# Eight groups' shifted tokens in one buffer, copied during the attention, and scales loaded early in a layer

## The chip, the cores and the metric

The kernel runs on one core of one Trainium2 chip. The metric is the device time of one execution in microseconds (us). The core has five engines with a queue each: PE (TensorE, matmuls), DVE (VectorE), ACT (ScalarE), POOL (GpSimd) and SP (SyncE, which here only issues DMA copies). An engine takes its own queue in order and waits for other engines, or for copies, on semaphores.

## What is computed

A cross attention block is followed by a feed-forward block that is itself a small transformer of six layers. Only the second is touched. Cut to what matters:

```python
def shift_tokens(t):                      # second half of the features comes from the token before
    a, s = jnp.split(t, 2, -1)
    s = jnp.pad(s, ((0, 0), (1, 0), (0, 0)))[:, :-1]
    return jnp.concatenate([a, s], -1)

for i in range(DEPTH):                    # DEPTH = 6; x is 64 sequences x 64 tokens x 128 features
    x = attn_layer(shift_tokens(x), Wqkv[i], q_scale[i], k_scale[i], Wo[i]) + x
    x = ffn_layer(shift_tokens(x), ln_g[i], ln_b[i], W1[i], b1[i], W2[i], b2[i]) + x
```

attn_layer projects to q, k and v (16 heads of 64), normalises q and k, scales them, rotates them, attends within a local window and projects back. ffn_layer normalises each token (mean and variance over its 128 features), multiplies by W1, gates with a gelu, and multiplies by W2.

## The kernel before

The 64 x 64 tokens are 32 tiles of 128 tokens (two sequences a tile, one token a partition). They stay on the chip in xf, with one padding tile at either end. All work is written out by hand for each engine, with semaphores between them; nothing is scheduled by a tool.

**First part.** The cross attention runs over 32 tiles. It uses the buffers wx, wxT (its weights), xpT and xv, which nothing uses afterwards. Its last step for a tile is norm_out (L1039, on DVE), which writes the normed tokens to xf and counts x_out; tile 31's is the last.

**A layer.** Each layer has an attention phase and an MLP phase. On entering a layer POOL splits the attention weights in two parts (wqkv_hi by a cast, L401, wqkv_lo by a subtraction, L403), and PE's first projection waits for that (w_split). The attention phase goes over 64 units, half the heads of a tile each. For a tile SP copies the shifted tokens from xf to xc (shifted_tile, L291: one copy of the unmoved half, L286, and one for each sequence of the moved half, L288, one partition further down). PE transposes xc (transpose_x, L718, with L720 and L721), which counts a_xT; SP waits for that count ahead of the next tile's copy, as xc is one buffer. A unit ends with residual (L1103, DVE), which adds the attention's output to xf and counts a_res. Row 0 of each sequence in the moved half stays zero: POOL clears xc and fxs once at the start.

**The MLP phase** takes the tiles in eight groups of four. For group g SP copies the shifted tokens of four tiles from xf to fxs (shifted_group, L297), a buffer of one group. DVE makes the statistics (stats_tokens: bn_stats L1180, bn_aggr L1184), POOL the reciprocal root (L455, L457), DVE the normed tokens (norm_tokens, L1192, which counts f_xn). PE transposes them (transposed, L867), ACT scales them twice (L590), POOL subtracts to get the lower part fx_lo (L460), PE multiplies by W1 (hidden), ACT and DVE gate (L599, L1201), PE multiplies by W2 (project_out), and DVE adds to xf (add_out, L1207, counts f_res). PE's order is hidden(g), transposed(g + 1), project_out(g); DVE's is norm(g + 1), gate(g), stats(g + 2), add_out(g). Groups 0 and 1 are begun in the last steps of the attention and just behind it.

**SP's order in a layer** sets when copies start: the tile copies; group 0's copy, once fxs is free and its four tiles have their residual; when the attention's last matmuls are done (a_y) the next layer's attention weights (load_attn) and the scales (load_scales, six copies); then, when the last residual is done, groups 1 to 7, each after f_xn of the group ahead of it; at last the next layer's first tiles.

## Time and profile before

| what | value |
|---|---|
| median of 3 runs | 3730.93 us (3730.53 to 3731.66) |
| the profiled execution, its own time | 3727.74 us |
| its span, first to last instruction | 3725.6 us |
| mean granted clock of PE | 0.961 |
| busy share of the span | PE 90%, DVE 82%, POOL 74%, PE's weight loads 74%, ACT 53% |
| DMA queue of SP, share of 16 engines' span | 5.2% |

The profile is of one execution. Busy shares are averages over the cross attention and the twelve phases of the layers. The chain that ended last goes back from the last instruction to what released it, step by step, and so tells which engine was waited for. In a timeline a row has its start in us, its length, engine, line, operation, tile written and tile read, and in brackets the idle time of the engine just ahead of it with what ended that. The granted clock is the share of TensorE's full clock (2.4 GHz) that it ran at; its other level is one half.

### The profile page before, as it was taken

Reading aid. Unit: us, or ns where it says so; the run is one execution under the profiler, and the core shown is the slowest. Engines: PE = TensorE matmul, PEld = TensorE weight load, DVE = VectorE, ACT = ScalarE, POOL = GpSimd, SP = SyncE. Lnnn points to the kernel's source line nnn. Section 1 sums busy time; section 2 is a strip of 40 time slices with the busy share of each in tenths; the row PEclk is TensorE's granted clock in tenths of the full one; section 3 lists DMA queues with packets and bytes.
Section 4 is the critical chain, followed back from the end, with each engine's and each line's share of the span. In section 5 each row is a group of like instructions: output and inputs, shape, how many; then the busy total and the mean of one; then the engine's idle time right before and its main releaser. Section 6 shows DMA issues by size and latency. Waiting matters only on the chain.

```text
span 3725.6 us, 119896 instructions
## 1 busy us (share of the span) xinstructions
PE 3341.5 (90%) x45750; PEld 2753.9 (74%) x45750; DVE 3071.8 (82%) x4961; ACT 1972.9 (53%) x3751; POOL 2756.3 (74%) x1891
## 2 busy tenths in 40 slices
PE   4666999997999997999997999997999997999997
PEld 3555788876788876788876788876788876788876
DVE  4887999985999985999984999984999984999985
ACT  2333566653566653566653566653566653566653
POOL 2334888883888883888883888883888883888882
PEclk8887999999999999999998999999999999999998
DMA  1001000001000001000001000001000001000001
GB/s 39 8 7 32 7 4 5 4 6 49 8 4 5 4 6 46 11 4 5 4 6 46 11 4 5 4 6 45 11 4 5 4 6 46 11 4 5 4 7 43
DMA packets 147822, 50.12 MB, mean 13 GB/s; under 512 B 124828, under 2 KB 146208, under 8 KB 146976
## 3 DMA queue, kind: packets, MB, share of 16 engines
q1 hardware_dynamic: 147744, 48.93, 5.2%
q8 instruction: 67, 1.10, 0.1%
q14 instruction: 11, 0.09, 0.0%
HBM read 21.75 MB, written 2.10 MB: 6 GB/s over the span
## 4 chain that ended last, share of the span: by engine, by line
PE 52%; DVE 16%; ACT 14%; issue 8%; SPq 3%; DMA 3%; POOL 2%; DVEq 1%; ACTq 0%; POOLq 0%
PE banks L623 33%; PE banks L757 9%; PE banks L746 6%; DVE t L1087 6%; ACT prob L536 6%; ACT sq L532 5%; DMA fxs<-xf 3%; ACT sq L528 3%; POOL frs L457 1%; PE banks L677 1%; DVE fst L1180 1%; SPq L288 1%; DVE x_l L994 1%; DVE x_p L1192 1%; PE banks L721 1%
## 5 line engine op out<-in xcount | busy, mean ns | idle before, releaser
L419 POOL TENSOR_TENSOR rinv<-rinv,neghalf 128x16 f32<-128x16 f32 x384 | 1124.1, 2927 | 32.1
L429 POOL TENSOR_TENSOR qk<-t,rinv 128x1024 f32<-128x1024 f32 x384 | 732.1, 1906 | 30.1
L528 ACT ACTIVATE sq<-banks 128x512 f32<-128x512 f32 x384 | 230.1, 599 | 982.5 <-PE banks L623 982.5
L623 PE MATMUL banks<-wqkv_hi,xs_hi 128*128 128x512 f32 (+1 forms) x1536 | 595.7, 388 | 47.7 <-DVE t L1087 20.0
L1072 DVE TENSOR_TENSOR t<-banks,tab 128x1024 f32<-128x1024 f32 x384 | 470.1, 1224 | 140.5 <-ACT sq L532 140.3
L623 PE MATMUL banks<-wqkv_hi,xs_lo 128*128 128x512 f32 (+1 forms) x1536 | 524.1, 341 | 0.1
L623 PE MATMUL banks<-wqkv_lo,xs_hi 128*128 128x512 f32 (+1 forms) x1536 | 523.7, 341 | 0.0
L411 POOL TENSOR_TENSOR sq<-sq 128x512 f32<-128x512 f32 x384 | 493.0, 1284 | 25.1 <-ACT sq L532 18.2
L1078 DVE TENSOR_TENSOR banks<-banks,tab 128x1024 f32<-128x1024 f32 x384 | 469.5, 1223 | 0.2
L1087 DVE TENSOR_TENSOR t<-banks,t 128x1024 f32<-128x1024 f32 x384 | 467.4, 1217 | 1.0
L757 PE MATMUL banks<-ident,qk 128*128 128x128 f32 x3072 | 437.8, 280 | 10.6 <-POOL qk L429 10.6
L541 ACT ACTIVATE qkT<-banks 128x512 f32<-128x512 f32 x768 | 424.1, 621 | 11.9 <-PE banks L757 11.7
L623 PE MATMUL banks<-wcur,oT 128*128 128x128 f32 x3120 | 413.2, 275 | 4.1 <-ACT oT L565 4.1
L757 PEld LDWEIGHTS banks<-ident,qk 128*128 128x128 f32 x3072 | 342.9, 141 | 55.7 <-POOL qk L429 11.9
L623 PEld LDWEIGHTS banks<-wcur,oT 128*128 128x128 f32 x3120 | 379.0, 192 | 5.9 <-ACT oT L565 5.5
L623 PEld LDWEIGHTS banks<-wqkv_hi,xs_hi 128*128 128x128 f32 x1536 | 292.3, 190 | 107.2 <-DVE t L1087 59.7
L623 PEld LDWEIGHTS banks<-wqkv_hi,xs_lo 128*128 128x128 f32 x1536 | 291.6, 190 | 36.4 <-DVE xs_lo L1062 0.8
L623 PEld LDWEIGHTS banks<-wqkv_lo,xs_hi 128*128 128x128 f32 x1536 | 293.6, 191 | 18.2
L746 PE MATMUL banks<-ident,prob 128*128 128x128 f32 x1536 | 254.2, 288 | 37.7 <-ACT prob L536 10.3
L623 PEld LDWEIGHTS banks<-qkT 64*64 64x64 f32 x12288 | 217.6, 136 | 85.9 <-issue 85.9
L1133 DVE TENSOR_TENSOR o<-banks,rl 128x512 f32<-128x512 f32 x384 | 265.5, 691 | 13.2
L1116 DVE TENSOR_TENSOR prob<-banks,negmax 128x512 f32<-128x512 f32 x384 | 265.4, 691 | 13.2
(122 smaller groups left out, 6273.4 us busy)
## 6 DMA issues: line engine op xcount, KB each, us to landing
wcur<-in_L_ffn_Wqkv_dram SPq DMA_DIRECT2D x6, 1536.0 KB, 6.3
xc<-xf SPq DMA_DIRECT2D x193, 32.0 KB
xc<-xf SPq DMA_DIRECT2D x386, 15.8 KB
fxs<-xf SPq DMA_DIRECT2D x48, 128.0 KB
fxs<-xf SPq DMA_DIRECT2D x96, 63.0 KB
wcur<-in_L_ffn_Wo_dram SPq DMA_DIRECT2D x6, 512.0 KB, 7.4
xr<-in_x_dram SPq DMA_DIRECT2D x4, 512.0 KB, 6.2
ctxs<-in_ctx_dram SPq DMA_DIRECT2D x32, 64.0 KB, 1.7
```

Source lines behind the costliest of these rows:

```text
L411: pool.tensor_tensor(sq[:, k, :, :, 0:DH // 2], sq[:, k, :, :, 0:DH // 2], sq[:, k, :, :, DH // 2:DH], ALU.add).then_inc(S("a_fold"), 1)
L419: pool.tensor_tensor(rinv[:, k, :, :], rinv[:, k, :, :], neghalf[:, :].rearrange("p (a b) -> p a b", a=2), ALU.pow).then_inc(S("a_rinv"), 1)
L429: pool.tensor_tensor(qk[:, k, :, :, :], t1[:, k, :, :, :], rinv[:, k, :, :].unsqueeze(3).to_broadcast([P, 2, HH, DH]), ALU.mult).then_inc( ...
L528: act.activation(sq[:, k, 0, :, :], src[:, 0, :].rearrange("p (h d) -> p h d", d=DH), ACT.Square).then_inc(S("a_sq_q"), 1)
L541: act.activation(qkT[:, a, :, :], TB[:, a, :].rearrange("p (r q) -> p r q", q=P), ACT.Copy).then_inc(S("a_qT" if a == 0 else "a_kT"), 1)
L623: return pe.matmul(dst, a, b, start=start, stop=stop, skip_group_check=True)
L746: m = pe.transpose(RB[:, 1, P * r:P * r + P], prob[:, r, :, :].rearrange("p h k -> p (h k)"), ident[:, :])
L757: m = pe.transpose(TB[:, a, P * r:P * r + P], qk[:, k, a, 2 * r:2 * r + 2, :].rearrange("p h d -> p (h d)"), ident[:, :])
L1072: dve.tensor_tensor(dst, pair[:, :, ::-1, :], by, ALU.mult).then_inc(S("a_prod"), 1)
L1078: dve.tensor_tensor(whole, whole, tab[:, 0:2, :, :].rearrange("p a h d -> p (a h d)"), ALU.mult).then_inc(S("a_direct"), 1)
L1087: dve.tensor_tensor(t1[:, k, :, :, :].rearrange("p a h d -> p (a h d)"), src.rearrange("p a n -> p (a n)"), t2[:, k, :, :, :].rearrange("p ...
L1133: dve.tensor_tensor(o[:, :, :, :].rearrange("p r h d -> p h r d"), OUT[:, :, :, 0:DH], rl[:, :, :, :].to_broadcast([P, 2, PAIRS, DH]), ALU ...
```

## The change

fxs gets room for all 32 tiles. To make that room it lies over the cross attention's xpT, xv, wx and wxT, as views of one buffer called wide; in the lists below fxs therefore reads as wide. SP issues the copy of group g, for g from 0 to 5, in the attention phase, ahead of the tile copies 4g + 8 to 4g + 11, as soon as the group's four tiles have their residual; groups 6 and 7 follow behind the last tile copy. The wait for f_xn goes; a copy waits for the landing of the copies ahead of it in its place. The scales of the next layer are loaded behind the copy of tile 7. As fxs now lies over other data, POOL clears its rows 0 and 64 (the moved half of all tiles) only when the cross attention has ended, ahead of the first layer. DVE addresses fxs by the group's number.

```diff
+        wide = sb("wide", [P, TILES * DM])
+        fxs = wide[:, :].rearrange("p (t d) -> p t d", d=DM)
+        xpT = wide[:, 0:2 * XG * P].rearrange("p (k j q) -> p k j q", k=2, q=P)
...
-        fxs = sb("fxs", [P, GT, DM])
...
             def shifted_group(l, g):
 
-                hold(sp, S("f_xn"), l * GROUPS + g)
-                token_shifted(lambda p, d: fxs[p, :, d],
+                hold(sp, fxs_loaded, (l * GROUPS + g) * 16 * PARTS)
+                hold(sp, S("a_res"), l * OUTS + 2 * GT * g + 2 * GT + 1)
+                token_shifted(lambda p, d: fxs[p, bass.ds(GT * g, GT), d],
                               lambda p, d: xf[p, bass.ds(GT * g + 1, GT), d], fxs_loaded)
...
                 load_mlp_weights(l)
-                with sp.Fori(3, TILES) as t:
+                with sp.Fori(3, 2 * GT) as t:
                     shifted_tile(l, t)
-                hold(sp, S("a_res"), l * OUTS + 2 * GT + 1)
-                shifted_group(l, 0)
+                hold(sp, S("tab_crossed"), l + 1)
+                hold(sp, S("tab_direct"), l + 1)
+                load_scales(l if last else l + 1)
+                with sp.Fori(0, GROUPS - 2) as g:
+                    shifted_group(l, g)
+                    for t in range(GT):
+                        shifted_tile(l, GT * g + 2 * GT + t)
+                shifted_group(l, GROUPS - 2)
+                shifted_group(l, GROUPS - 1)
                 if not last:
                     hold(sp, S("a_y"), (l + 1) * OUTS)
                     load_attn(l + 1)
-                hold(sp, S("tab_crossed"), l + 1)
-                hold(sp, S("tab_direct"), l + 1)
-                load_scales(l if last else l + 1)
-                hold(sp, S("a_res"), (l + 1) * OUTS)
-                with sp.Fori(1, GROUPS) as g:
-                    shifted_group(l, g)
                 hold(sp, S("f_res"), l * GROUPS + 1)
                 shifted_tile(l + 1, 0)
...
-            hold(sp, S("shifted_cleared"), 2)
+            hold(sp, S("shifted_cleared"), 3)
             hold(sp, S("x_out"), TILES)
...
-            for shifted in (xc[:, :], fxs[:, :, :]):
-                pool.memset(shifted, 0.0).then_inc(S("shifted_cleared"), 1)
+            pool.memset(xc[:, :], 0.0).then_inc(S("shifted_cleared"), 1)
...
             rstd_out(TILES - 1)
+            pool.wait_ge(S("x_out"), TILES)
+            for row in (0, SEQ):
+                pool.memset(fxs[row:row + 1, :, DM // 2:DM], 0.0).then_inc(S("shifted_cleared"), 1)
+            pool.wait_ge(S("shifted_cleared"), 3)
             with pool.Fori(0, DEPTH) as l:
...
-                        m = dve.bn_stats(fst[:, t, :], fxs[:, t, :])
+                        m = dve.bn_stats(fst[:, t, :], tile_of(fxs, GT * g + t))
...
-                        m = dve.tensor_scalar(fxn[:, t, :], fxs[:, t, :], fmv[:, t, 0:1], frs[:, t:t + 1],
+                        m = dve.tensor_scalar(fxn[:, t, :], tile_of(fxs, GT * g + t), fmv[:, t, 0:1], frs[:, t:t + 1],
                                               ALU.subtract, ALU.mult)
```

How the order of instructions moves, at the three places that matter. First SP's queue in a layer, before: the end of the scales, and the loop over groups 1 to 7 (fxs is the groups' buffer, xf the tokens; the ISA rows hold waits or addresses).

```order
L257 DMA scales<-in_L_ffn_k_scale_dram 128x64
L257 DMA scales<-in_L_ffn_k_scale_dram 128x32 x2
L320 UNCONDITIONAL_BRANCH
L320 ISA
L286 ISA
L286 DMA fxs<-xf 128x4x64
L288 ISA
L288 DMA fxs<-xf 63x4x64
L288 ISA
L288 DMA fxs<-xf 63x4x64
L320 REGISTER_ALU
L320 COMPARE_AND_BRANCH
```

SP's queue with the change: the loop in the attention phase, from its entry to the first of the four tile copies that follow a group's copy (wide is fxs; three more tile copies of the same kind follow).

```order
L316 UNCONDITIONAL_BRANCH
L316 ISA
L210 ISA
L287 ISA x2
L287 DMA wide<-xf 128x4x64
L289 ISA
L289 DMA wide<-xf 63x4x64
L289 ISA
L289 DMA wide<-xf 63x4x64
L210 ISA
L287 ISA
L287 DMA xc<-xf 128x64
```

The group copies have moved from a loop behind the scales to a loop among the tile copies; a tile copy now stands behind a group's copy and its waits.

POOL at the entry to the first layer, with the change (wide is fxs, two rows of one partition each; before, the branch and the cast stood right behind the tensor_tensor).

```order
L363 TENSOR_TENSOR x_rs<-x_rs,neghalf 128x1
L400 MEMSET wide 1x32x64 x2
L402 UNCONDITIONAL_BRANCH
L402 ISA
L407 CAST wqkv_hi<-wcur 128x2048
```

Two memsets, behind a wait for x_out, are now ahead of the split of the first layer's weights.

DVE at the entry of the MLP loop, with the change (fst, fmv are statistics, x_p the normed tokens; before, the four rows of tensor_scalar were one row x4 with no ISA row).

```order
L1186 BN_STATS fst<-wide 128x6 x4
L1190 BN_AGGR fmv<-fst 128x2 x4
L1219 UNCONDITIONAL_BRANCH
L1219 ISA
L1198 ISA
L1198 TENSOR_SCALAR x_p<-wide,fmv,frs 128x128
L1198 ISA
L1198 TENSOR_SCALAR x_p<-wide,fmv,frs 128x128
L1198 ISA
L1198 TENSOR_SCALAR x_p<-wide,fmv,frs 128x128
L1198 ISA
L1198 TENSOR_SCALAR x_p<-wide,fmv,frs 128x128
```

In the loop each norm, and each bn_stats alike, has an address instruction of its own ahead of it.

## Rows read from the trace of the kernel before

**Rows 1.** The chain that ended last, shares of the span by line.

```profile
PE banks L623 33%; PE banks L757 9%; PE banks L746 6%; DVE t L1087 6%; ACT prob L536 6%; ACT sq L532 5%; DMA fxs<-xf 3%; ACT sq L528 3%; POOL frs L457 1%; PE banks L677 1%; DVE fst L1180 1%; SPq L288 1%; DVE x_l L994 1%; DVE x_p L1192 1%; PE banks L721 1%
```

**Rows 2.** Timeline of DVE: end of the second layer's attention, groups 1 and 2 behind it.

```profile
1403.56 0.29 DVE L1103 TENSOR_TENSOR xf<-xf,banks 128x128 f32<-128x128 f32 x1 [2.59 <-PE banks L623]
1415.17 0.88 DVE L1180 BATCH_NORM_STATS2 fst<-fxs 128x6 f32<-128x128 f32 x4 [11.33 <-DMA fxs<-xf]
...
1423.63 0.87 DVE L1180 BATCH_NORM_STATS2 fst<-fxs 128x6 f32<-128x128 f32 x4 [2.39 <-DMA fxs<-xf]
...
1426.62 1.12 DVE L1192 TENSOR_SCALAR x_p<-fxs,fmv,frs 128x128 f32<-128x128 f32 x4 [0.94 <-POOL frs L457]
```

**Rows 3.** Timeline of SP, the same place: its DMA issues.

```profile
1403.78 0.38 SPq L248 DMA_DIRECT2D wcur<-in_L_ffn_Wqkv_dram  x1
...
1410.29 0.71 SPq L286 DMA_DIRECT2D fxs<-xf  x1
```

**Rows 4.** Timeline of DVE, group 1's statistics in the third and the last layer.

```profile
1975.67 0.87 DVE L1180 BATCH_NORM_STATS2 fst<-fxs 128x6 f32<-128x128 f32 x4 [11.67 <-DMA fxs<-xf]
...
3647.90 0.87 DVE L1180 BATCH_NORM_STATS2 fst<-fxs 128x6 f32<-128x128 f32 x4 [4.66 <-DMA fxs<-xf]
```

**Rows 5.** Timeline of PE, L867: T(1), T(2), T(3), T(7) of layer one; T(0), T(1), T(2) of two.

```profile
860.66 1.12 PE L867 MATMUL banks<-ident,x_p 128*128 128x128 f32 x4 [14.45 <-DVE x_p L1192]
870.41 0.60 PE L867 MATMUL banks<-ident,x_p 128*128 128x128 f32 x4
877.95 0.60 PE L867 MATMUL banks<-ident,x_p 128*128 128x128 f32 x4
...
911.39 0.66 PE L867 MATMUL banks<-ident,x_p 128*128 128x128 f32 x4 [0.66 <-DVE x_p L1192]
...
1390.73 0.66 PE L867 MATMUL banks<-ident,x_p 128*128 128x128 f32 x4 [2.94 <-DVE x_p L1192]
1419.33 1.12 PE L867 MATMUL banks<-ident,x_p 128*128 128x128 f32 x4 [14.41 <-DVE x_p L1192]
1427.98 0.60 PE L867 MATMUL banks<-ident,x_p 128*128 128x128 f32 x4
```

**Rows 6.** Timeline of POOL in the second layer's MLP, two operations.

```profile
1430.37 1.27 POOL L460 TENSOR_TENSOR fx_lo<-x_qm,fx_hi 128x512 fp32r<-128x512 f32 x1 [3.78 <-ACT x_qm L590]
...
1434.03 1.03 POOL L457 TENSOR_TENSOR frs<-fve,neghalf 128x4 f32<-128x4 f32 x1
```

**Rows 7.** Windows behind T(0), layers two and four; third number from the end is granted clock.

```profile
1391.30:1394.70 3.40, 3.40 (x71) 2.74 (x71) 1.47 (x3) 1.45 (x2) 1.27 (x1) 0.51 0.02 5
...
2512.40:2515.80 3.40, 3.29 (x76) 2.33 (x76) 2.11 (x5) 1.45 (x2) 1.08 (x1) 1.00 0.02 5
```

**Rows 8.** Timelines of POOL, DVE and PE: a memset at the start, entry to layer one.

```profile
2.07 1.81 POOL L351 MEMSET x_pT<- 128x2048 f32 x1
...
351.70 0.34 DVE L1039 TENSOR_SCALAR xf<-xr,x_mv,x_rs 128x128 f32<-128x128 f32 x1
...
356.27 1.88 POOL L401 CAST wqkv_hi<-wcur 128x2048 fp32r<-128x2048 f32 x1
356.34 1.89 DVE L1039 TENSOR_SCALAR xf<-xr,x_mv,x_rs 128x128 f32<-128x128 f32 x1 [1.20 <-POOL x_rs L361]
...
363.98 0.79 PE L623 MATMUL banks<-wqkv_hi,xs_hi 128*128 128x512 f32 x1 [1.27 <-POOL wqkv_lo L403]
```

**Rows 9.** Timeline of SP in the second layer's attention: last tile copy, group 0's.

```profile
1346.51 0.55 SPq L286 DMA_DIRECT2D xc<-xf  x1
...
1349.25 0.72 SPq L286 DMA_DIRECT2D fxs<-xf  x1
```

**Rows 10.** Timeline of PE there: the transposes of the last three tiles.

```profile
1331.58 0.27 PE L720 MATMUL banks<-ident,xc 128*128 128x128 f32 x1
...
1345.83 0.27 PE L720 MATMUL banks<-ident,xc 128*128 128x128 f32 x1
...
1360.13 0.27 PE L720 MATMUL banks<-ident,xc 128*128 128x128 f32 x1
```

More of the change, by code:

```diff
@@ L78, in gated_flamingo_kernel @@
         maskb = sb("maskb", [P, TILES, SEQ], bf16)
-        wx = sb("wx", [P, 4, DM])
-        wxT = sb("wxT", [P, 4, DM])
+        wide = sb("wide", [P, TILES * DM])
+        fxs = wide[:, :].rearrange("p (t d) -> p t d", d=DM)
+        xpT = wide[:, 0:2 * XG * P].rearrange("p (k j q) -> p k j q", k=2, q=P)
+        xv = wide[:, 2 * XG * P:3 * XG * P].rearrange("p (k b j g d) -> p k b j g d", k=4, b=2, g=2, d=XD)
+        wx = wide[:, 3 * XG * P:3 * XG * P + 4 * DM].rearrange("p (n d) -> p n d", n=4)
+        wxT = wide[:, 3 * XG * P + 4 * DM:3 * XG * P + 8 * DM].rearrange("p (n d) -> p n d", n=4)
         bcol = sb("bcol", [P, 2])
@@ L128, in gated_flamingo_kernel @@
         xk = xb("k", [P, 2, P])
-        xv = xb("v", [P, 4, 2, XG, 2, XD])
         xnm = xb("nm", [P, XH])
@@ L133, in gated_flamingo_kernel @@
         xrl = xb("rl", [P, 2, XH])
-        xpT = xb("pT", [P, 2, XG, P])
         xo = xb("o", [P, DM])
```

## The prediction

> **What bounds the kernel now.** I began with the chain that ended last. PE holds 52% of it, mostly L623, the helper through which nearly all matmuls go; but "DMA fxs<-xf" is there with 3% [rows 1]. 3% of 3725.6 us is some 110 us, in which the kernel waits for a copy from on-chip memory to on-chip memory. Next I read the timeline of SP and of DVE at the end of the second layer's attention, and PE's starts of L867, the four transposes that open a group of the MLP. I call their start T(g), g from 0 to 7. What the reader is to see is two different losses.
>
> The first is a **gap**. DVE ends the attention's last residual at 1403.56+0.29 = 1403.85 and then stands for 11.33 us until the shifted tokens of group 1 are there [rows 2]. SP issues that copy at 1410.29 only, since ahead of it on its queue stand the next layer's attention weights (from 1403.78, when the last heads' matmuls are done) and six loads of scales [rows 3]. The gap is 11.67 us in the third layer, and 4.66 us in the last, which loads no attention weights [rows 4].
>
> The second is the **pace of the groups**. T(1) to T(7) takes 911.39 - 860.66 = 50.73 us, 8.45 us a group [rows 5]. There is one buffer, so a group's copy waits until the norm before it has read it, and the next statistics wait 2.39 us for its landing [rows 2]. PE itself needs less: from 870.41 to 877.95, where the copy happened to be early and PE has no idle time ahead of its transposes, a group took 7.54 us [rows 5].
>
> **The change part by part.** The sum is made against the profiled execution, 3727.74 us (span 3725.6 and some 2.1 around it). The median of the runs shown, 3730.93, lies 3.2 above it, and I add that at the end. Under 0.2% (7.5 us) a measurement of this kernel tells nothing from no change.
>
> *The gap goes.* Group 1's copy is now issued in the middle of the attention, so the statistics follow the last residual at once. From there to T(1) nothing changes: 1419.33 - 1415.17 = 4.16 us [rows 2, 5]. Five layers lie between 11.33 and 11.67, middle 11.5, and one has 4.66 [rows 2, 4]: 5 x 11.5 + 4.7 = **-62.2 us**.
>
> *The groups run at PE's pace.* What is late next? The lower part that POOL makes for group 2 ends at 1430.37+1.27 = 1431.64. POOL's reciprocal root for group 3 stands behind it on the queue; it can then end some 1.3 us later (its two operations, the second 1.03), at 1433.0 [rows 6], and the four norms of 1.1 us [rows 2] end at 1434.1. PE at its own pace reaches T(3) at 1427.98 + 7.54 = 1435.5. So the norm has 1.4 us of cover; each us that it lost beyond them would cost 30 intervals x 1 = 30 us. I take 7.54 for the five intervals after T(2), 37.7 a layer.
>
> The first interval is longer, by the clock. T(1) to T(2) took 8.65 us in the second layer and 9.75 in the first, and the transposes at T(1), after 14.41 us of idle time, took 1.12 us in place of 0.60 [rows 5]: PE restarts at the lower of its two clock levels (1.2 GHz), and half of such a stretch is lost. With the change PE idles from 1404.9 to 1403.85 + 4.2 = 1408.1, 3.2 us. The nearest row is the idle time of 2.94 us ahead of T(0) [rows 5]: after it the clock was 0.51 for 3.4 us in one layer, and 1.00 in another [rows 7]. The first costs 3.4 / 2 = 1.7 us, so 9.2; the second nothing, so 7.54. I take 9.0, nearer to the first, and keep 7.54 and 9.75 as ends. A layer then has 9.0 + 37.7 = 46.7 in place of 50.73: 6 x 4.0 = **-24.2 us**.
>
> *The start of the first layer is later.* POOL now waits for the last row of the normed tokens (norm_out, L1039) and clears two rows of fxs, 32 x 64 elements each, ahead of the split of the first weights, and PE waits for that split (1.27 us of idle time put down to wqkv_lo at 363.98) [rows 8]. A memset of 2048 elements a partition took 1.81 us; on one partition none is shown. It lies between nothing and twice 1.81; I take 1.81, since the elements a partition are the same. norm_out took 1.89 us beside the cast at 356.27 and 0.34 one tile earlier with POOL idle [rows 8]; POOL now waits for it, so I take 0.34. Then x_out comes near 356.8, the memsets end near 360.5, and the cast starts 4.2 us later than at 356.27: **+4.2 us**, once. Ends: +0.7 if the memsets cost nothing, +5.7 if norm_out stays at 1.89. The Trainium skill (SBUF — State Buffer, Who interferes with whom) says of this place that VectorE and GpSimd share a pair of ports, that a tensor_scalar can take both, and that whoever issues first holds the pair while the other is blocked; by it the 1.89 us are the cast's doing, and it would be +4.2 with it and +5.7 without.
>
> *Dynamic addresses.* The DVE's norms and statistics of a group get a register instruction each. No row prices one alone. They stand behind operations of 0.28 us on average (1.12 for four [rows 2]), so that only the first, right after a wait, should be seen. As an estimate I take 0.1 us ahead of T(1) a layer, a third of such an operation, **+0.5 us**; ends 0 and 2.4, all four of them at that price.
>
> *The copies in the attention.* Six of eight groups' copies stand between tile copies, 36 places in all; groups 6 and 7 follow the last tile. Such a place is in the trace: group 0's copy is issued at 1349.25, right behind the last tile's. The tile before it took 1345.83 - 1331.58 = 14.25 us on PE, the one over it 1360.13 - 1345.83 = 14.30 [rows 9, 10]. So 0, at most 36 x 0.05 = 1.8. What hides it is SP's idle time: of 14.3 us the issue of a tile copy takes 2.7 at most (1346.51 to 1349.25), a group's 4.9 with its landing (1410.29 to 1415.17). In the one place of a layer that also has the scales (6.5 us of queue now, the weights among it [rows 3]) it is 14.1 at the outside; without this cover the tile copy would be late by the excess. The attention weights move behind group 7's copy, less than 4.9 us later, and nobody needs them before POOL splits them at the layer's end, behind group 7's lower part: nothing. The last layer's scales, loaded and never used, leave the tail of its gap with the gap.
>
> Sum: -62.2 - 24.2 + 4.2 + 0.5 = -81.7; 3727.74 - 81.7 = 3646.0, and with the 3.2 us **3649**.
>
> **The rivals.** *The clock stays up.* After 3.2 us of idle time PE goes on at full clock, as in the one layer of the two [rows 7]: T(1) to T(2) is 7.54, a further 6 x 1.46 = 8.8 us go, and with the start it is 3640. Against it is the other layer, whose idle time was 0.3 us shorter than what I expect here; I give it 0.12.
>
> *Another chain takes the copy's place.* The loop of norm, POOL and transposes has 1.4 us of cover by my count; eight register instructions on DVE in each group, or POOL's order (lower part ahead of the next root), might eat them. Were the 8.45 us kept, only the gap would go: 3730.9 - 62.2 + 4.2 + 0.5 = 3673. For it speaks that POOL's own times are rough, against it the interval of 7.54 [rows 5], in which those chains ran as well: 0.10. In between, at 7.9 us, it costs 10.8.
>
> *Slower: tile copies late behind the group copies.* SP takes its queue in order, and a group's copy waits for a residual (a_res) ahead of the next four tile copies. If that residual came long after the tile's transposes, the tile copy behind it would start late. A tile copy is no larger than a group's and so needs 4.9 us at most to issue and land, out of 14.3; 9.4 us are free. Above that every us costs 36; at a whole tile late it is 36 x 4.9 = 176 us, 3825, and it becomes a loss from some 12 us on. Against it: a_res 8g+9 comes in the same step (of 7.1 us) in which the transposes are that release the tile copy ahead: 0.02.
>
> *The change does not do what it says.* If group 1's copy were still not there at the end of the attention (SP being more than 40 tiles behind), the gap would stay and the start be dearer: 3735. 0.01.
>
> **How the numbers follow.** The forecast has 0.73, the rivals 0.12, 0.10, 0.02 and 0.01, and 0.02 are for what I don't see. Low end: clock up (-8.8) and a cheap start (-3.5): 3636.5. High end: first intervals of 9.75 (+4.5), groups at 7.9 (+10.8), the dear start (+1.5), register instructions and copies seen (+3.7): 3669.5. This range takes in the first rival and leaves out the others, some 0.15 in all. Faster: 0.73 + 0.12 + 0.10 and a part of the unseen, 0.96; slower 0.025, no change 0.015.
>
> **What would show it.** In the profile after: no DVE idle time before bn_stats in the MLP; T(1) some 4.2 us behind the last residual; T(2) to T(7) every 7.5 us with no PE idle time; PE's idle time ahead of T(1) down from 14.4 to 3.2, with a low clock of some 3 us after it; two memsets of 1.8 us on POOL ahead of the first cast, and PE's first projection some 4 us later; tiles of 14.3 us in the attention. I am wrong in size if T(2) to T(3) is above 8 (the norm is then late), or if the first interval is near 7.5, and wrong in kind if PE waits for xc in the attention.

## The result, and the profile after

| | before | after |
|---|---|---|
| median (lowest to highest), us | 3730.73 (3730.29 to 3731.66) | 3644.9 (3638.97 to 3646.62) |
| profiled execution: time, span, us | 3727.74, 3725.6 | 3643.78, 3642.0 |
| mean granted clock of PE | 0.961 | 0.968 |
| busy share of the span: PE, DVE, POOL | 90%, 82%, 74% | 92%, 84%, 76% |

The changed kernel takes 0.9767 of the time (95% interval 0.975 to 0.9784). 3649 was forecast, with a range of 3636.5 to 3669.5.

The chain that ended last, after, shares of the span by line (L629 is L623 of before; lines of the compute engines are shifted by 6):

```profile
by line: PE banks L629 42.8%; PE banks L763 9.7%; issue 7.0%; PE banks L752 6.6%; DVE t L1093 6.4%; ACT prob L542 6.2%; ACT sq L538 5.1%; PE banks L683 1.3%; DVE x_l L1000 1.0%; PE banks L727 1.0%; DVE x_nm L987 1.0%; POOL wqkv_lo L409 0.9%
```

The 3% of "DMA fxs<-xf" [rows 1] are gone, and L629 has 10 points more. The end of the second layer's attention on DVE, after:

```profile
1396.10 0.29 DVE L1109 TENSOR_TENSOR xf<-xf,banks 128x128 f32<-128x128 f32 x1 [3.23 <-PE banks L629]
1396.31 0.86 DVE L1186 BATCH_NORM_STATS2 fst<-wide 128x6 f32<-128x128 f32 x4
...
1399.40 1.12 DVE L1198 TENSOR_SCALAR x_p<-wide,fmv,frs 128x128 f32 x4 [1.69 <-POOL frs L463]
```

The statistics of group 1 have no bracket: they follow the last residual with no idle time, where they waited 11.33 us before [rows 2]. PE's transposes in the same layer, T(0) to T(3), and the granted clock (third number from the end) of two first intervals and of a later one:

```profile
1382.75 0.66 PE L873 MATMUL banks<-ident,x_p 128*128 128x128 f32 x4 [2.93 <-DVE x_p L1198]
...
1400.58 0.65 PE L873 MATMUL banks<-ident,x_p 128*128 128x128 f32 x4 [2.18 <-DVE x_p L1198]
...
1409.86 0.60 PE L873 MATMUL banks<-ident,x_p 128*128 128x128 f32 x4
...
1417.39 0.60 PE L873 MATMUL banks<-ident,x_p 128*128 128x128 f32 x4
```

```profile
1400.58:1409.86 9.28, 9.28 (x47) 7.96 (x48) 6.08 (x18) 2.82 (x4) 2.49 (x3) 0.82 0.61 221
3029.88:3038.70 8.82, 8.82 (x46) 7.78 (x47) 6.07 (x18) 2.82 (x4) 2.49 (x3) 0.82 0.66 232
864.56:872.10 7.54, 7.54 (x47) 6.17 (x46) 5.12 (x17) 3.39 (x5) 2.49 (x3) 1.00 0.01 3
```

PE is busy for the whole of all three stretches (second number), so it does not wait. The clock differs (0.82 against 1.00), and so does the DMA share behind it (0.61 and 0.66 against 0.01, as the weights' load runs beside the first intervals); stats_ahead below tells the two apart. From T(2) on the groups follow every 7.54 us with no bracket, so PE never waits; before, a bracket of 0.6 us and an interval of 8.45 was the rule [rows 5].

The entry to the first layer, after, on POOL, DVE and PE, to be read against [rows 8]:

```profile
361.10 0.56 POOL L363 TENSOR_TENSOR x_rs<-x_rs,neghalf 128x1 f32<-128x1 f32 x1 [0.18 <-POOL x_rs L361]
362.10 3.65 POOL L400 MEMSET wide<- 1x2048 f32 x2 [0.44 <-DVE xf L1045]
366.08 1.89 POOL L407 CAST wqkv_hi<-wcur 128x2048 fp32r<-128x2048 f32 x1 [0.34 <-POOL wide L400]
368.15 4.50 POOL L409 TENSOR_TENSOR wqkv_lo<-wcur,wqkv_hi 128x2048 fp32r<-128x2048 f32 x1 [0.18 <-POOL wqkv_hi L407]
...
361.69 0.35 DVE L1045 TENSOR_SCALAR xf<-xr,x_mv,x_rs 128x128 f32<-128x128 f32 x1 [1.20 <-POOL x_rs L363]
...
372.78 0.79 PE L629 MATMUL banks<-wqkv_hi,xs_hi 128*128 128x512 f32 x1 [2.48 <-POOL wqkv_lo L409]
```

PE's idle time ahead of T(1), added over the six layers, fell from 80.5 to 17.8 us. Cutting both spans at T(0), T(1) and T(7) of every layer, and adding over the layers, gives where the 83.6 us of span come from. Each row is the sum of differences of PE's starts in the timeline:

| stretch, us | before | after | difference |
|---|---|---|---|
| start to the first T(0) | 831.8 | 839.6 | +7.8 |
| T(0) to T(1), six layers | 164.9 | 103.0 | -61.9 |
| T(1) to T(7), six layers | 304.3 | 279.7 | -24.6 |
| T(7) to the next T(0), five | 2401.7 | 2397.0 | -4.7 |
| last T(7) to the end | 22.9 | 22.8 | -0.1 |

### The profile page after: what moved, and what is told of

It reads as the page before. It is cut to its first block, busy times and chain, and to the rows that moved or that the text cites. A ratio compares the mean times of both kernels' runs of the same rounds, so it can differ in the third digit from the quotient of the medians.

```text
span 3642.0 us, 119989 instructions
## 1 busy us (share of the span) xinstructions
PE 3339.8 (92%) x45750; PEld 2755.4 (76%) x45750; DVE 3073.9 (84%) x4961; ACT 1968.5 (54%) x3751; POOL 2753.1 (76%) x1892
## 4 chain that ended last, share of the span: by engine, by line
PE 63%; DVE 13%; ACT 12%; issue 7%; POOL 3%; DVEq 1%; SPq 0%; DMA 0%; POOLq 0%; ACTq 0%
PE banks L629 43%; PE banks L763 10%; PE banks L752 7%; DVE t L1093 6%; ACT prob L542 6%; ACT sq L538 5%; PE banks L683 1%; DVE x_l L1000 1%; PE banks L727 1%; DVE x_nm L987 1%; POOL wqkv_lo L409 1%; PE banks L873 1%; PE banks L726 1%; DVE banks L1084 0%; DVE xf L1109 0%
## 5 line engine op out<-in xcount | busy, mean ns | idle before, releaser
L629 PE MATMUL banks<-wqkv_hi,xs_hi 128*128 128x512 f32 (+1 forms) x1536 | 595.5, 388 | 41.9 <-issue 13.8
L629 PE MATMUL banks<-wqkv_lo,xs_hi 128*128 128x512 f32 (+1 forms) x1536 | 523.1, 341 | 0.0
L629 PE MATMUL banks<-wqkv_hi,xs_lo 128*128 128x512 f32 (+1 forms) x1536 | 522.6, 340 | 0.0
L547 ACT ACTIVATE qkT<-banks 128x512 f32<-128x512 f32 x768 | 424.8, 623 | 17.6 <-PE banks L763 17.4
L629 PE MATMUL banks<-wcur,oT 128*128 128x128 f32 x3120 | 413.6, 276 | 4.1 <-ACT oT L571 4.1
L763 PEld LDWEIGHTS banks<-ident,qk 128*128 128x128 f32 x3072 | 342.2, 141 | 61.2 <-POOL qk L435 18.3
L629 PEld LDWEIGHTS banks<-wcur,oT 128*128 128x128 f32 x3120 | 379.6, 192 | 5.7 <-ACT oT L571 5.5
L629 PEld LDWEIGHTS banks<-wqkv_hi,xs_hi 128*128 128x128 f32 x1536 | 292.2, 190 | 101.5 <-DVE t L1093 52.9
L629 PEld LDWEIGHTS banks<-wqkv_hi,xs_lo 128*128 128x128 f32 x1536 | 291.1, 190 | 35.9
L629 PEld LDWEIGHTS banks<-wqkv_lo,xs_hi 128*128 128x128 f32 x1536 | 293.2, 191 | 17.9
L629 PEld LDWEIGHTS banks<-qkT 64*64 64x64 f32 x12288 | 216.9, 135 | 85.6 <-issue 85.6
L1122 DVE TENSOR_TENSOR prob<-banks,negmax 128x512 f32<-128x512 f32 x384 | 265.6, 692 | 13.3
```

Of the source, the lines that this page charges most:

```text
L547: act.activation(qkT[:, a, :, :], TB[:, a, :].rearrange("p (r q) -> p r q", q=P), ACT.Copy).then_inc(S("a_qT" if a == 0 else "a_kT"), 1)
L629: return pe.matmul(dst, a, b, start=start, stop=stop, skip_group_check=True)
L763: m = pe.transpose(TB[:, a, P * r:P * r + P], qk[:, k, a, 2 * r:2 * r + 2, :].rearrange("p h d -> p (h d)"), ident[:, :])
L1122: dve.tensor_tensor(prob[:, :, :, :].rearrange("p r h k -> p h r k"), SC, negmax[:, :, :].unsqueeze(3).to_broadcast([P, 2, PAIRS, SEQ]), A ...
```

## The experiments

One theory was tested: two separate losses are gone, the gap (group 1's copy stood behind weights and scales) and the pace (a copy waited for the norm ahead of it), and a small cost at the start has come in. Its rivals: one part alone does it all; another chain than the copy sets the pace; the tile copies pay for it. The stretches of the profiled executions, as in the table above (us), with the median time of each kernel and its ratio to the kernel before. A kernel named gap_only keeps only the gap's part of the change, pace_only only the pace's. The profiled execution need not be the median one: in gap_pace, res_plus2 and clear_dma it is the longest of its kernel, 4.1 to 6.5 us above the median.

| kernel | start | T(0) to T(1) | T(1) to T(7) | T(7) to T(0) | median | ratio (95%) |
|---|---|---|---|---|---|---|
| scales_only | 835.1 | 151.7 | 304.0 | 2399.1 | 3715.88 | 0.996 (0.9944 to 0.9975) |
| pace_only | 834.9 | 165.7 | 282.8 | 2398.7 | 3707.36 | 0.9939 (0.9924 to 0.9954) |
| gap_only | 839.1 | 106.8 | 342.2 | 2407.4 | 3720.07 | 0.9973 (0.9959 to 0.9986) |
| gap_pace | 835.8 | 99.7 | 307.6 | 2408.5 | 3672.66 | 0.9841 (0.9826 to 0.9857) |
| two_bufs | 833.5 | 103.0 | 283.4 | 2398.6 | 3644.74 | 0.9768 (0.9755 to 0.9781) |
| scales_late | 837.0 | 105.1 | 280.1 | 2396.8 | 3645.26 | 0.9769 (0.9754 to 0.9784) |
| res_plus2 | 837.1 | 103.6 | 281.6 | 2404.3 | 3645.08 | 0.9761 (0.9746 to 0.9776) |
| res_plus4 | 897.5 | 104.9 | 282.6 | 2698.2 | 4007.75, one run | |
| clear_dma | 834.6 | 105.1 | 281.4 | 2402.1 | 3641.45 | 0.9756 (0.9743 to 0.977) |
| stats_ahead | 838.6 | 85.5 | 271.9 | 2400.5 | 3618.92 | 0.9697 (0.9683 to 0.9712) |
| stats_clear | 836.8 | 85.2 | 272.0 | 2399.5 | 3615.62 | 0.9692 (0.9679 to 0.9705) |
| two_bufs_stats | 834.5 | 87.7 | 271.8 | 2403.2 | 3622.11 | 0.9701 (0.9688 to 0.9715) |

### The gap alone brought back

```diff
+                with sp.Fori(2 * GT, TILES) as t:
+                    shifted_tile(l, t)
+                shifted_group(l, 0)
+                if not last:
+                    hold(sp, S("a_y"), (l + 1) * OUTS)
+                    load_attn(l + 1)
                 hold(sp, S("tab_crossed"), l + 1)
                 hold(sp, S("tab_direct"), l + 1)
                 load_scales(l if last else l + 1)
-                with sp.Fori(0, GROUPS - 2) as g:
+                hold(sp, S("a_res"), (l + 1) * OUTS)
+                with sp.Fori(1, GROUPS) as g:
                     shifted_group(l, g)
...
```

> The changed kernel with its eight buffers and no wait for the norm, but with groups 1 to 7 and the scales at their old place behind the attention weights. My theory: this brings back the gap alone. T(0) to T(1) is some 27.5 us again and T(1) to T(7) stays near 46.6, with a first interval up to 1 us longer for the longer idle time: 3645 + 62 = 3707, up to 3713 us. Rival (copies of seven groups in a row on SP's queue land no faster than the old ones did): T(1) to T(7) goes up to 50.7, and the time to 3730.

3707.36 us. T(0) to T(1) is back at 165.7 (before 164.9), and T(1) to T(7) stays at 282.8, 3.1 above the changed kernel, all of it in the first intervals (8.7 to 10.1 us); the thirty later ones are 7.53 to 7.55. The copies that now follow each other on SP are issued every 4.8 us, which is faster than PE's 7.54. So the two losses are separate, and the gap is worth the 62 us that the sum gave it.

### The scales alone moved

```diff
-                with sp.Fori(3, TILES) as t:
+                with sp.Fori(3, 2 * GT) as t:
                     shifted_tile(l, t)
+                hold(sp, S("tab_crossed"), l + 1)
+                hold(sp, S("tab_direct"), l + 1)
+                load_scales(l if last else l + 1)
+                with sp.Fori(2 * GT, TILES) as t:
+                    shifted_tile(l, t)
```

(and the same three lines taken away behind load_attn, in the kernel before)

> The kernel before with one thing alone: the scales are loaded behind tile 7's copy. My theory: the scales hold SP for 5.2 us in each of five gaps (from their first issue at 1405.09 to the group copy's at 1410.29 in the second layer), the last layer's were not waited for; the gap of 11.5 falls to some 6.3 us and the pace stays: 3731 - 5 x 5.2 = 3705 us. Rival (the landing of the weights or of the copy sets the gap, not the issues ahead of it): within 5 us of 3731.

3715.88 us: a gain of 15, and neither 26 nor nothing. The chain of waits at the end of the second layer's attention, in this kernel (start, length, what):

```profile
1405.25 0.36 SPq L248
1405.80 0.39 SPq L249
1406.68 2.22 SPq L286
1409.05 0.86 SPq L288
1410.05 4.91 DMA fxs<-xf
1414.98 0.89 DVE fst L1182 x4
```

and in the kernel before:

```profile
1405.09 2.31 SPq L257
...
1410.29 0.71 SPq L286
1411.15 0.86 SPq L288
1412.14 3.01 DMA fxs<-xf
1415.17 0.89 DVE fst L1180 x4
```

What is issued right behind the weights is held up by some 2 us in its issue: a scale before (2.31, the next ones 0.33 to 0.38), the group's first copy now (2.22 in place of 0.71); in two_bufs below it is the group's last two copies (3.98 for both, where 1.8 is usual). And the copy lands in 4.91 us in place of 3.01. What the scales had seemed to cost was largely the weights: 2 MB, whose landing takes 6.5 and 7.9 us by the page's list of DMA issues. The DMA packets of this kernel show it, in two windows, 1405 to 1412.2 and 1412.2 to 1415:

```profile
DMA packets 880, 1.95 MB, mean 271 GB/s; under 512 B 16, under 2 KB 752, under 8 KB 752
DMA packets 1354, 0.41 MB, mean 146 GB/s; under 512 B 1066, under 2 KB 1354, under 8 KB 1354
```

The larger load of the weights moves in packets of 12 KB, the group's copy in 1016 packets of 256 bytes, and none of these is in the first window (its 16 small ones have 4 bytes). The copy is issued at 1406.68, but its first packet starts at 1412.22, when the last packet of 12 KB has ended at 1411.58. In each of the five layers that load weights it starts 0.6 to 1.1 us behind that end. From the weights' first issue to the statistics it is 9.73 us in place of 11.39, 1.7 less and not 5.2. PE's idle time ahead of T(1) falls by 1.7 to 2.4 us in each of these five layers, 10.1 in all with the last; the other 3.1 us that T(0) to T(1) lost were not followed. The Trainium skill (DMA: Bandwidth & Descriptors, Queues, rings and completion order) says that one issuing engine has one ring on each of the same DMA engines and that descriptors are consumed in ring order; by that a copy issued behind the weights also moves behind them, and these rows agree.

> The changed kernel with the scales' loads back at their old place behind the attention weights. My theory: with the groups copied in the attention nothing that is waited for stands behind the scales on SP's queue, and the tables need them only behind the last norms, some 45 us later, so this part of the change is worth nothing by itself: 3645 us, within 4. Rival (the loads hold back what is left behind them): T(0) to T(1) or the entry to the next layer longer, 5 layers x 3 us, 3660.

Here the changed kernel has only its scales back behind the attention weights (the first diff's lines, moved alone): 3645.26 us, no change. So the 62 us are saved by group 1's copy standing ahead of the weights; the scales' move adds nothing to that.

### The pace alone brought back

```diff
                 if not last:
                     hold(sp, S("a_y"), (l + 1) * OUTS)
                     load_attn(l + 1)
+                with sp.Fori(2, GROUPS) as g:
+                    hold(sp, S("f_xn"), l * GROUPS + g)
+                    shifted_group(l, g)
```

(the loop in the attention ends with group 1)

> The changed kernel, but groups 2 to 7 are copied in the MLP again, each only when the norm of the group ahead has been made (f_xn); groups 0 and 1 keep their early copies and the scales their early place. My theory: the gap and the pace have two causes, and this brings back the pace alone. The stretch T(0) to T(1) stays at some 17 us (gap gone), T(1) to T(7) goes from 46.6 to some 50.7 us, so 3645 + 6 x 4.1 = 3669 us. Rival (another chain than the copy sets the pace, and the one early copy is what gave it back): T(1) to T(7) stays at 46.6 and the time at 3645.

3720.07 us, far from both. The gap stays gone, but the later intervals are 9.2 to 9.6 us, longer than in the kernel before. SP and DVE behind T(1) in the second layer, this kernel:

```profile
1418.55 0.76 SPq L287 DMA_DIRECT2D wide<-xf  x1
1419.58 1.97 SPq L289 DMA_DIRECT2D wide<-xf  x2
```

```profile
1416.72 1.12 DVE L1201 TENSOR_SCALAR x_p<-wide,fmv,frs 128x128 f32 x4 [1.70 <-POOL frs L466]
...
1423.34 0.87 DVE L1189 BATCH_NORM_STATS2 fst<-wide 128x6 f32 x4 [3.53 <-DMA wide<-xf]
```

From the end of a norm (1417.84) to its successor's statistics it is 5.50 us, where it was 4.36 before: SP has two more waits and an address to compute ahead of the issue (0.71 us behind the norm's end, not 0.23), and the issues are longer. These 1.1 us come back in the interval, 9.53 in place of 8.45. The experiment had changed more than it meant to. Groups account for 62.5 of the 75 us above the changed kernel; some 10 lie in T(7) to T(0), in two layers above all, and were not followed. It was done again with the old copy's way, in the kernel before with early scales and two buffers: groups 0 and 1 (par is None) are copied in the attention, a later group with the single wait and the fixed addresses of the kernel before.

```diff
-        fxs = sb("fxs", [P, GT, DM])
+        fxs = sb("fxs", [P, 2 * GT, DM])
...
-                hold(sp, S("f_xn"), l * GROUPS + g)
-                token_shifted(lambda p, d: fxs[p, :, d],
+                if par is None:
+                    par = g
+                    hold(sp, fxs_loaded, (l * GROUPS + g) * 16 * PARTS)
+                else:
+                    hold(sp, S("f_xn"), l * GROUPS + g)
+                token_shifted(lambda p, d: fxs[p, GT * par:GT * par + GT, d],
```

> The kernel with two buffers of the run above, but a group from the third on is copied only when the norm of the group right ahead has been made, with the same single wait on SP and the same fixed addresses as in the kernel before. It repeats the test that failed with the eight buffers, where two more waits and computed addresses on SP had lengthened the copy's way from norm to statistics from 4.36 to 5.50 us and the pace with it from 8.45 to 9.53. My theory: the copy's way is the pace, so the old way gives the old pace: later intervals 8.45 us, the first some 9.5, T(1) to T(7) 51.8 against 47.2 in the kernel with two buffers, time 3645 + 27 = 3672 us. Rival (something else of the eight-buffer test slowed the groups, and the early start alone gives the pace): later intervals 7.54 or above 9, time 3645 or above 3700.

```profile
1412.18 0.66 PE L878 MATMUL banks<-ident,x_p 128*128 128x128 f32 x4 [0.40 <-DVE x_p L1203]
...
1420.61 0.66 PE L878 MATMUL banks<-ident,x_p 128*128 128x128 f32 x4 [0.65 <-DVE x_p L1203]
...
1429.07 0.66 PE L878 MATMUL banks<-ident,x_p 128*128 128x128 f32 x4 [0.67 <-DVE x_p L1203]
```

T(2), T(3) and T(4) of the second layer are 8.43 and 8.46 us apart, each with the old bracket of 0.65 us, and the time is 3672.66. With the gap gone and the copy's way as before, the old pace is there. The way norm, copy, statistics, root, norm was the pace; a longer way gives a longer interval, one for one. (T(7) to T(0), 2408.5, is again some 10 us longer than in the changed kernel, in an execution 4.1 above its kernel's median; no run explains the rest.)

### Two buffers in place of eight

```diff
+                hold(sp, S("f_xn"), l * GROUPS)
+                for g in range(2):
+                    hold(sp, S("a_res"), l * OUTS + 2 * GT * g + 2 * GT + 1)
+                    shifted_group(l, g, None)
...
+                    hold(sp, S("f_xn"), l * GROUPS + g - 1)
+                hold(sp, fxs_loaded, (l * GROUPS + g) * 16 * PARTS)
```

(on the kernel before with early scales and the two buffers of the diff above, cleared at the start)

> The kernel before with room for two groups of shifted tokens instead of one or eight, in memory of its own that is cleared at the start of the program; groups 0 and 1 are copied in the attention, a later group when the norm of the group two ahead has been made; scales early. My theory: one group ahead is all that the pace needs (a copy takes 4.9 us from issue to landing, a group 7.5), so both gains stay and the late clearing at the start of the first layer goes (+3.5 us in the changed kernel): 3641 us; 3636 if the 5.4 us that the changed kernel lost ahead of its first changed instruction come from its buffers too. Rival (room for eight is needed): T(1) to T(7) above 48 us and a time above 3650.

3644.74 us, the changed kernel's time. One group ahead gives PE's pace: from T(3) on 7.53 to 7.55 us. The first interval is longer, 9.25 to 9.61, as group 2's copy now stands behind the weights; SP and DVE in the second layer of this kernel:

```profile
1391.18 0.36 SPq L248 DMA_DIRECT2D wcur<-in_L_ffn_Wqkv_dram  x1
...
1392.85 0.73 SPq L286 DMA_DIRECT2D fxs<-xf  x1
1393.73 3.98 SPq L288 DMA_DIRECT2D fxs<-xf  x2
```

```profile
1400.67 0.88 DVE L1191 BATCH_NORM_STATS2 fst<-fxs 128x6 f32<-128x128 f32 x4 [3.45 <-DMA fxs<-xf]
```

The first intervals cost 3.7 us over the six layers and eat what the missing late clearing gives (3.5).

### Late group copies, made on purpose

```diff
-                hold(sp, S("a_res"), l * OUTS + 2 * GT * g + 2 * GT + 1)
+                hold(sp, S("a_res"), l * OUTS + 2 * GT * g + 2 * GT + 1 + later)
```

(later is 2 in res_plus2 and 4 in res_plus4, for groups 0 to 5, and 0 for the last two)

> The changed kernel, but the copies of groups 0 to 5 wait for a residual one tile (two units) later, and so SP holds the tile copies behind them back. My theory (the tile copies have 9.4 us to spare of a tile's 14.3): the group's copy is then issued 14.3 us later, just as the next tile copy is released, and holds that one back by the 3 us of its own issues; PE sees nothing: T(7) to the next T(0) stays at 479 to 482 us and the time at 3645. Rival (the tile copies are late as soon as a group's copy stands ahead of them): 36 waits of some 3 us in front of PE's transposes of xc, 100 us more.

> The same with a residual two tiles later: the mishap of my slower rival, made on purpose. My theory: the tile copy behind a group's copy is held back by 14.3 + 3 = 17.3 us, of which 9.4 are free; PE waits some 8 us for xc at each of 36 places: 36 x 8 = 285 us more, 3930 us, of which each layer carries 47 between T(7) and the next T(0). Rival (the tiles run ahead by more than one, so that the order of SP's queue does not matter at this size): 3645.

One tile later costs nothing, 3645.08 us: the tile copy behind the group's was issued at 1128.54 in place of about 1125, and PE took it at 1138.82 without waiting. Two tiles later, SP and PE at one of the 36 places, and the clock of PE behind it:

```profile
1218.24 0.74 SPq L287 DMA_DIRECT2D wide<-xf  x1
1219.16 1.89 SPq L289 DMA_DIRECT2D wide<-xf  x2
1221.41 0.57 SPq L287 DMA_DIRECT2D xc<-xf  x1
```

```profile
1224.98 0.48 PE L726 MATMUL banks<-ident,xc 128*128 128x128 f32 x1 [7.52 <-DMA xc<-xf]
```

```profile
1225.39:1229.81 4.42, 4.42 (x71) 3.37 (x71) 2.53 (x5) 0.33 (x1) 0.00 (x0) 0.50 0.07 15
```

PE waits 7.52 us for xc, close to the 8 expected; at all 36 places it is 7.43 to 7.71. But 363 / 36 = 10.1 us are lost at a place: behind the wait PE runs at 0.50, the lower of its two levels, for 4.42 us, which loses 2.2 more. 7.5 + 2.2 leaves 0.4 that was not followed.

### The start, and what is left of the gap

```diff
-            pool.wait_ge(S("x_out"), TILES)
-            for row in (0, SEQ):
-                pool.memset(fxs[row:row + 1, :, DM // 2:DM], 0.0).then_inc(S("shifted_cleared"), 1)
-            pool.wait_ge(S("shifted_cleared"), 3)
...
             shifted_tile(0, 1)
+            for row in (0, SEQ):
+                sp.dma_start(fxs[row:row + 1, :, DM // 2:DM],
+                             xc[row:row + 1, DM // 2:DM].unsqueeze(1).to_broadcast([1, TILES, DM // 2])).then_inc(S("fxs_zero"), 16)
```

> The changed kernel without the two late memsets on POOL: two DMA copies of the zeros in xc's rows 0 and 64, issued behind the first layer's first two tile copies, clear the rows. My theory: the first projection then follows POOL's last root of the cross attention by 8.2 us as in the kernel before, instead of 11.7: -3.5 us, 3641, though runs differ by as much in the cross attention. Rival (PE's start waits for something else of the new order, or the DMA copies make a tile copy late): no gain in that interval, or a PE wait on xc in the first tiles.

3641.45 us. From the start of POOL's last root of the cross attention to PE's first projection it is 8.23 us here, as in the six other kernels without the late memsets (8.23 to 8.24, the kernel before among them); in the seven with them it is 11.68 to 11.69. The price is 3.45 us. The 95% intervals of this ratio and of the changed kernel's overlap; the stretch shows the gain, the times alone don't.

```diff
-                run_steps(dve, l, step, {0: lambda: stats_tokens(0), 1: lambda: norm_tokens(0)})
+                run_steps(dve, l, step, {0: lambda: stats_tokens(0), 1: lambda: norm_tokens(0),
+                                        3: lambda: stats_tokens(1)})
                 hold(dve, wm_loaded, (l + 1) * 16 * MLP_DMAS)
                 residual(l, UNITS, TILES - 1, YL)
-                stats_tokens(1)
```

> The changed kernel with the statistics of group 1 on DVE ahead of the attention's last residual instead of behind it, which its early copy now allows. My theory: what is left of the stretch T(0) to T(1), 3.1 us of PE's idle time, is the chain residual, statistics, reciprocal root, norm; with the statistics and the root made earlier, the norm follows the residual at once and ends while PE still works on hidden(0): idle time ahead of T(1) 0 to 0.5 us, 6 x -2.9 = -17; and PE no longer drops to its lower clock, so the first interval goes from 8.9 to 7.5: 6 x -1.4 = -8. Time 3645 - 25 = 3620 us; 3627 if the clock drops all the same. Rival (another chain is as late: the gate's activation, the lower part or the weights): idle time moves to project_out(0) or hidden(1), and the time stays above 3640.

3618.92 us. DVE and PE in the second layer of this kernel, and two windows, a first interval and the stretch T(0) to T(1) of the changed kernel for its clock and busy share of PE:

```profile
1388.72 0.86 DVE L1186 BATCH_NORM_STATS2 fst<-wide 128x6 f32<-128x128 f32 x4
...
1391.39 0.29 DVE L1109 TENSOR_TENSOR xf<-xf,banks 128x128 f32<-128x128 f32 x1 [1.28 <-PE banks L629]
1391.85 1.12 DVE L1198 TENSOR_SCALAR x_p<-wide,fmv,frs 128x128 f32 x4 [0.17 <-POOL frs L463]
```

```profile
1393.03 0.66 PE L873 MATMUL banks<-ident,x_p 128*128 128x128 f32 x4 [0.27 <-DVE x_p L1198]
1400.65 0.60 PE L873 MATMUL banks<-ident,x_p 128*128 128x128 f32 x4
```

```profile
1393.03:1400.65 7.62, 7.62 (x46) 6.33 (x47) 6.00 (x18) 3.27 (x5) 2.50 (x3) 1.00 0.80 259
```

```profile
1382.70:1400.60 17.90, 13.93 (x149) 10.74 (x149) 6.30 (x22) 7.07 (x11) 2.52 (x3) 0.81 0.11 22
```

PE's idle time ahead of T(1) is 0 to 0.3 us in all six layers, the six first intervals are 7.54 to 7.66, at a clock of 1.00. T(0) to T(1) lost 17.4 us against the changed kernel (17 expected) and T(1) to T(7) 7.8 (8 expected). This also settles what the first interval's 1.4 us were: the same work on PE at the lower clock level. The weights' load is beside it here too (DMA share 0.80), and the interval is within 0.1 us of 7.54.

> Both edits of the two runs above in one kernel. My theory: their places are apart, so the gains add: -25 and -3.5 us, 3616 us. Rival: the two together give less than 24 us.

3615.62 us with both edits, 29 below the changed kernel and 115 below the one before. It is the lowest median of the study; its runs (3614.81 to 3618.87) overlap those of stats_ahead (3615.36 to 3622.38).

> The kernel with two buffers in their own memory, with two edits: group 1's statistics ahead of the last residual, as in the run above, and group 2's copy ahead of the attention weights on SP, since in the run with two buffers it landed late behind them (DVE waited 3.45 us for it, and the first interval was 9.5 us instead of 8.9). My theory: T(0) to T(1) 14.4, all intervals 7.55 and no late clearing, as in the best kernel so far: 3616 us. Rival (with two buffers a copy behind the weights is late anyway, group 3's now): intervals T(2) to T(4) above 8.5 us, 3622 to 3628.

```diff
+                shifted_group(l, 2, 0)
                 if not last:
                     hold(sp, S("a_y"), (l + 1) * OUTS)
                     load_attn(l + 1)
```

3622.11 us (3616.75 to 3624.75), where stats_clear has 3614.81 to 3618.87. The rival is out, since every interval from T(1) on is 7.53 to 7.63. What remains above stats_clear in the profiled executions, 3.7 us of span, is 2.5 in T(0) to T(1), where two layers took 16.5 and 16.8 us at a clock of 0.72 and 0.70 and the four others 13.3 to 14.3 at 0.88 to 1.00, and 3.7 in T(7) to T(0), less 2.3 at the start. Whether the two buffers cause any of it stays open.

## Why the prediction came out as it did

- **The gap, -62.2.** Measured -61.9. From the end of the last residual to T(1) it was 86.9 us over the six layers and is 25.1: all but 0.1 of the 61.9 lie in the stretch that the prediction named. pace_only brings it back alone, and scales_only shows that the order on SP matters by the weights' transfer more than by the six scales. The prediction named both, without a price for either, so its sum did not rest on the split; the expectation of scales_only, 5.2 us a layer for the scales, did and failed.
- **The pace, -24.2.** Measured -24.6: later intervals 7.53 to 7.55, first ones 8.71 to 9.28, mean 8.90 where 9.0 was taken. The cover of 1.4 us is there: the norms end 1.28 to 1.42 us ahead of T(3) to T(7) in all six layers (0.06 ahead of T(4) to T(7) in the kernel before). The 9.0 was a choice between two rows that showed either clock level, so that its closeness is in part luck: in the 3.4 us behind T(0), after an idle time of 2.9 us in every layer, the clock lies between 0.51 and 1.00 in the changed kernel too. The rival of another chain (0.10) is refuted by these intervals, and gap_pace shows the copy's way to be the old pace. The rival of the clock that stays up (0.12) is refuted by the 0.81 to 0.84 of all six first intervals; stats_ahead shows what it would have given, 7.8 us, had the idle time not been there.
- **The start of the first layer, +4.2.** The mechanism was right, the size not: 3.45. The memsets took 3.65 for two and norm_out 0.35, as taken; the cast begins 4.5 us later relative to the last root, where 4.2 was taken. But the subtraction behind it (wqkv_lo) took 4.50 us in place of 5.52, which the sum had carried over unchanged. In the kernel before, DVE's two table products ran beside POOL's subtraction (6.67 us for both, from 358.27, when the cast had just ended); now they run beside the memsets, 362.07 to 364.43, and are over when the subtraction begins. The subtraction takes 5.52 in all seven kernels without the late memsets and 4.50 in all seven with them.
- **Dynamic addresses, +0.5.** From the statistics to T(1) it is 4.27 to 4.28 us in the six layers, 4.15 to 4.17 before: 0.7 us in all, inside the stretch of the gap.
- **Copies in the attention, 0, and the slower rival.** Nothing was lost: behind the entry to the first layer PE nowhere waits for a tile copy. res_plus2 shows one tile of slack, res_plus4 that the mishap is real and dearer than the rival's price for the wait alone.
- **Scales and attention weights, 0.** scales_late bears out the scales. The weights' later place was not tried alone.
- **Not in the sum.** The first T(0) came 7.8 us later, of which 3.45 are the edit. 5.35 lie ahead of the late memsets: POOL's last root starts at 361.10 in place of 355.75; and 1.0 came back between PE's first projection and T(0). The new buffers need not be the cause: pace_only has the same cross attention as the changed kernel and reaches that root at 356.49. Over all fourteen profiles it lies between 355.75 and 361.10, 358.0 on average in the five without the shared buffer and 359.0 in the nine with it; with such a spread an effect of a us is neither shown nor excluded. PE's clock differs, in the stretch 100 to 300 us, of the changed kernel and of pace_only:

```profile
100.00:300.00 200.00, 147.67 (x2574) 120.37 (x2574) 161.50 (x335) 77.94 (x146) 71.58 (x105) 0.78 0.02 7
```

```profile
100.00:300.00 200.00, 139.33 (x2592) 115.44 (x2592) 163.14 (x338) 79.07 (x149) 71.69 (x105) 0.85 0.03 7
```

  T(7) to T(0) gave 4.7 back; single layers of it lie at 478.2 to 482.5 us in kernels that have the same instructions there, so this is spread too. The clock is not all of it, as two_bufs, at 0.78 too, reaches that root at 357.70. Why the cross attention differs between executions stays open. The later start and these 4.7 us roughly cancel, and that is luck: it is part of why 3646.0, forecast for the profiled run, came within 2.2 us of 3643.78. The terms alone, with the measured start, would have given -61.9 - 24.6 + 3.45 = -83.1. The 3.2 us that were added for the median were 1.1 (3644.9 against 3643.78), so that the 3649 lies 4.1 above the median.

## What to carry to other kernels

A copy that waits on its queue behind a large load pays for the load's transfer as well as for its issues, so put the small urgent copy ahead of the large one before thinning out what is between. One buffer makes the way read, copy, use, read again into the pace; a second one ends that, and room for eight groups in place of two bought 3.7 us here, in the first intervals, where two_bufs copies group 2 behind the weights; whether it is behind the 6.5 us between the medians of two_bufs_stats and stats_clear is open. When data comes earlier, move the work on it earlier too: the statistics moved ahead of the last residual gave another 26 us that the early copy had made possible and not taken.

## What was unexpected in the hardware

- POOL's subtraction and DVE's two table products in the kernel before, and the products in the changed one:

```profile
358.34 5.52 POOL L403 TENSOR_TENSOR wqkv_lo<-wcur,wqkv_hi 128x2048 fp32r<-128x2048 f32 x1 [0.18 <-POOL wqkv_hi L401]
358.27 6.67 DVE L1147 TENSOR_TENSOR tab<-rot,scales 128x1024 f32<-128x1024 f32 x2
```

```profile
362.07 2.36 DVE L1153 TENSOR_TENSOR tab<-rot,scales 128x1024 f32<-128x1024 f32 x2
```

  The row of 6.67 us is one product of 1.23 and one of 5.52; beside POOL's memsets they take 1.22 and 1.23. The first starts ahead of POOL's subtraction, which then takes 5.52 us in place of 4.50; the second starts behind the subtraction and ends 1.1 us after it, so that it seems to stand until the subtraction is done. The Trainium skill (SBUF — State Buffer, Who interferes with whom) says that a VectorE instruction with two inputs in SBUF contends with a GpSimd instruction that reads SBUF and not with one that only writes it. These numbers agree, and norm_out's 0.35 us with POOL waiting, against 1.89 beside the cast [rows 8], agrees with what the prediction cited of that section.
- A memset of 2048 elements on one partition takes 1.8 us, the same as one on 128 partitions [rows 8].
- A wait of 7.5 us on PE cost 10.1, on average over the 36 places of the one run of res_plus4: the stretch behind the one shown ran at half the clock for 4.4 us.
